# Layer 1 of a two-layer graph network summed in groups of one 128-edge chunk in place of two, with VectorE's tile numbers loaded four at a time

### What does this kernel compute?

```python
def layer0(h, src, dst, W_l, b_l, W_r):          # 6250 nodes, 106250 edges sorted by dst, 512 features
    x_l = h @ W_l.T + b_l
    agg = segment_sum(x_l[src], dst, num_segments=6250)
    deg = segment_sum(ones, dst, num_segments=6250)
    return agg / maximum(deg, 1)[:, None] + h @ W_r.T

def layer1(h, src, dst, W_self, b_self, W_neigh, b_neigh, gamma, beta):
    msg = h[dst] @ W_neigh.T + b_neigh
    neigh = segment_sum(msg, src, num_segments=6250)     # the other way round: gathered by dst, summed by src
    deg = maximum(segment_sum(ones, src, num_segments=6250), 1)
    x = h + relu(h @ W_self.T + b_self + neigh / deg[:, None])
    return layernorm(x) * gamma + beta

x = layernorm(x + layer0(x, ...))
x = layernorm(x + layer1(x, ...))
```

### Which lines change?

Layer 1's groups become one chunk each. The count of groups is rounded up to a multiple of 32, which gives 896 groups and 896 chunks. VectorE makes one addition for each chunk, and TensorE starts and stops a PSUM sum for each chunk. The list of PSUM pairs is now 16 long for the 16 buffers and ends with pair 1, so that around its end a pair comes back after two groups in place of three. The loads of tile numbers stand together, four ahead of four additions, and the places (`where`), the list and the arrays of indices of layer 1 are 896 wide. Layer 0 keeps its 464 groups of two chunks.

```diff
@@ -32,8 +32,8 @@
     EC = -(-(-(-E // P)) // U) * U
     EFULL, EREST = E // EC, E - E // EC * EC
 
-    GROUP = (2, 2)
-    GROUPS = [-(-(-(-E // (P * g)) + T - 1) * g // U) * U // g for g in GROUP]
+    GROUP = (2, 1)
+    GROUPS = [-(-(-(-E // (P * g)) + T - 1) * g // n) * n // g for g, n in zip(GROUP, (U, 2 * U))]
 
     assert all((E + T * (P * g - 1)) // (P * g) <= n for n, g in zip(GROUPS, GROUP))
     CHUNKS = [n * g for n, g in zip(GROUPS, GROUP)]
@@ -124,7 +124,7 @@
 
         g_idx = [sb(f"g_idx{l}", [P, CHUNKS[l]], i32) for l in range(2)]
         g_loc = [sb(f"g_loc{l}", [P, CHUNKS[l]], f32) for l in range(2)]
-        g_tile = [sb(f"g_tile{l}", [1, CHUNKS[0]], i32) for l in range(2)]
+        g_tile = [sb(f"g_tile{l}", [1, CW], i32) for l in range(2)]
         dst_next = g_idx[1][:, 0:EC]
         past = g_loc[1][0:T, :]
         idx_ring = sb("idx_ring", [P, 2 * U], i32)
@@ -136,7 +136,7 @@
         HB = 4
         apart = sb("apart", [P, 2 * HB, P], f16)
         row_unit = sb("row_unit", [P, 1], f32)
-        PAIR = [0, 1, 2, 0, 1, 2, 0, 1]
+        PAIR = [0, 1, 2, 0, 1, 2, 0, 1, 2, 0, 1, 2, 0, 1, 2, 1]
         G1 = GROUP[1]
         assert len(PAIR) * G1 == U and CHUNKS[1] % (2 * U) == 0
 
@@ -644,7 +644,7 @@
                 dve.wait_ge(s["cscol"], 1)
                 V.tensor_copy(cs_col[:], ps[0:T, 6, 0:1]).then_inc(s["cscp"], 1)
                 dve.wait_ge(s["cscp"], 1)
-                V.tensor_scalar(past, iota_chunk[0:T, :], cs_col[:, 0:1], None, ALU.is_ge).then_inc(s["past"], 1)
+                V.tensor_scalar(past, iota_chunk[0:T, 0:CHUNKS[1]], cs_col[:, 0:1], None, ALU.is_ge).then_inc(s["past"], 1)
                 link(V.tensor_scalar(base[:], cs_col[:], float(P * g), None, ALU.mult))
                 link(V.scalar_tensor_tensor(start_i, ahead, base[:, 0:1], count_of, ALU.add, ALU.subtract))
                 link(V.tensor_scalar(part_i, start_i, 7, 6, ALU.arith_shift_right, ALU.logical_shift_left))
@@ -838,10 +838,13 @@
                 V.tensor_scalar(loc_ring[:, slot * H:slot * H + H], g_loc[1][:, ds(j * H, H)], -1.0, None, ALU.mult)
                 V.tensor_copy(idx_ring[:, slot * H:slot * H + H], g_idx[1][:, ds(j * H, H)]).then_inc(s_idx, 1)
 
-            def add_group(i, q):
+            def load_tile(i, q):
+
+                return dve.value_load(g_tile[1][0:1, ds(2 * len(PAIR) * i + q, 1)], min_val=0, max_val=T - 1)
+
+            def add_group(i, q, tile):
 
                 n = 2 * len(PAIR) * i + q
-                tile = dve.value_load(g_tile[1][0:1, ds(n, 1)], min_val=0, max_val=T - 1)
                 dve.wait_ge(s_acc, group0(1) + n)
                 dve.wait_ge(s_mm, chunk0(1) + G1 * (n + 1))
                 pair = PAIR[q % len(PAIR)]
@@ -855,11 +858,13 @@
                     b = G1 * q // H
                     if G1 * q % H == 0 and not (last and b >= 2):
                         hand_batch(2 * U // H * i + b + 2, (b + 2) % 4)
+                    if q % HB == 0:
+                        tiles = [load_tile(i, q + k) for k in range(HB)]
                     if q % len(PAIR) == 2 and beside[q // len(PAIR)] is not None:
                         add_beta(beside[q // len(PAIR)])
                     if q % len(PAIR) == len(PAIR) - 1 and side[q // len(PAIR)] is not None:
                         evict(side[q // len(PAIR)])
-                    add_group(i, q)
+                    add_group(i, q, tiles[q % HB])
 
             for layer in range(2):
                 iters = CHUNKS[layer] // U
```

### Where does the old version spend its time?

The page is one execution under the profiler, slowest core; times in us unless marked ns, Lnnn a source line. Parts: engine busy times, 40 slices in busy tenths (PEclk is TensorE's granted clock), DMA queues, the critical chain, the costliest instruction groups (busy, mean ns, idle before and its releaser), DMA issues.

```text
span 3148.4 us, 57167 instructions
## 1 busy us (share of the span) xinstructions
PE 2626.8 (83%) x11696; PEld 1185.0 (38%) x11696; DVE 2037.3 (65%) x4780; ACT 1307.2 (42%) x3568; POOL 1997.7 (63%) x2069
## 2 busy tenths in 40 slices
PE   4288999999999999999998677777776777776996
PEld 2033444444444444454554222222232223221443
DVE  7898999999999999955555333333333333332798
ACT  3502444444444444422222344444444433432576
POOL 0476777777777777600000777777777777775676
PEclk9599999999999999999999888989889998865999
DMA  5677777777777777733333888888888888878675
GB/s 191 216 212 213 207 203 206 207 205 208 205 206 205 206 207 205 200 97 102 106 103 101 260 250 246 254 245 250 247 250 248 249 246 251 234 211 157 212 247 204
DMA packets 236727, 650.93 MB, mean 207 GB/s; under 512 B 38792, under 2 KB 39622, under 8 KB 236676
## 3 DMA queue, kind: packets, MB, share of 16 engines
q0 software_dynamic: 148480, 488.56, 55.7%
q1 hardware_dynamic: 87716, 160.50, 15.2%
q10 hardware_dynamic: 480, 1.28, 0.2%
HBM read 573.05 MB, written 77.13 MB: 207 GB/s over the span
## 4 chain that ended last, share of the span: by engine, by line
PE 49%; DMA 20%; issue 11%; DVE 10%; POOL 5%; DVEq 2%; ACT 2%; POOLq 0%; ACTq 0%; SPq 0%
PE ps L988 47%; DMA rows<-table,idx_ring 8%; DMA flat<-table,idx_ring 8%; POOL rows L505 3%; DVE onehot L763 1%; POOL flat L505 1%; DVE where L797 1%; DMA table<-rows 1%; DMA edges<-table,idx_ring 1%; DVE acc L776 1%; DVE spot L791 1%; DVEq L770 1%; PE ps L1163 1%; PE ps L1166 1%; DMA g_loc<-table,idx_ring 1%
## 5 line engine op out<-in xcount | busy, mean ns | idle before, releaser
L988 PE MATMUL ps<-rows,onehot 128*128 128x512 f16 x4176 | 888.0, 329 | 267.1 <-DMA rows<-table,idx_ring 171.7
L489 POOL DMA_INDIRECT rows<-table,idx_ring x928 | 897.7, 967 | 301.1 <-PE ps L988 166.0
L850 DVE TENSOR_TENSOR acc<-acc,ps 128x513 f32 x464 | 319.8, 689 | 796.1 <-PE ps L988 793.5
L988 PE MATMUL ps<-where,put 128*128 128x464 f16 x3328 | 786.4, 358 | 27.4 <-ACT put L1264 27.2
L988 PEld LDWEIGHTS ps<-rows,onehot 128*128 128x128 bf16 x4176 | 383.7, 102 | 801.9 <-DMA rows<-table,idx_ring 168.0
L1263 ACT ACTIVATE put<-spot,flat 128x128 f16<-128x128 f16 x832 | 324.5, 390 | 678.0 <-DVE spot L791 545.9
L505 POOL DMA_INDIRECT rows<-table,idx_ring x464 | 439.3, 947 | 169.1 <-issue 104.5
L988 PE MATMUL ps<-w_b,flat 128*128 128x512 f32 x784 | 415.5, 643 | 0.0
L797 DVE TENSOR_SCALAR where<-iota_chunk,hi_ring 128x928 f16<-128x928 f16 x832 | 394.0, 474 | 0.0
L988 PEld LDWEIGHTS ps<-where,put 128*128 128x128 f16 x3328 | 263.5, 96 | 300.1 <-DVE where L797 28.1
L776 DVE TENSOR_TENSOR acc<-acc,ps 128x513 f32 x464 | 317.3, 684 | 48.5 <-issue 31.2
(11 more groups left out here) (205 smaller groups left out, 2518.7 us busy)
## 6 DMA issues: line engine op xcount, KB each, us to landing
table<-rows SPq DMA_DIRECT2D x98, 257.0 KB, 3.9
rows<-table,idx_ring POOLq DMA_INDIRECT x1392, 3.8
h_scratch<-rows SPq DMA_DIRECT2D x49, 256.0 KB, 2.0
flat<-h_scratch SPq DMA_DIRECT2D x49, 256.0 KB, 5.0
hb_scratch<-spot SPq DMA_DIRECT2D x49, 256.0 KB, 3.9
u_scratch<-flat SPq DMA_DIRECT2D x49, 256.0 KB, 3.8
rows<-h_scratch SPq DMA_DIRECT2D x49, 256.0 KB, 3.1
flat<-hb_scratch SPq DMA_DIRECT2D x49, 256.0 KB, 3.6
```

What stands on the lines that cost most here:

```text
L489: nc.gpsimd.indirect_dma_start(out=rows[:, k % GB, :], out_offset=None, in_=tables[layer][:, :], in_offset=bass.IndirectOffsetOnAxis(ap=id ...
L850: V.tensor_tensor(tile_acc, tile_acc, part, ALU.add).then_inc(s_acc, 1)
L988: return nc.tensor.matmul(*args, skip_group_check=True, **kw)
```

### What were the times without the change?

| | |
|---|---|
| timed runs of the kernel | 3157.73, 3159.76, 3159.88 us |
| median of the timed runs | 3159.76 us |
| span of the profiled execution, first to last instruction | 3148.4 us |
| mean granted TensorE clock over the span | 0.923 |
| busy share of the span | PE 83%, DVE 65%, POOL 63%, ACT 42% |
| chain that ended last | PE 49%, DMA 20%, issue 11%, DVE 10%, POOL 5% |

### What happened to the run time?

New time over old: 1.0653, so slower.

The kernel became slower: 3365.64 us median of four runs (3365.00 to 3365.95) against 3158.74 us, the median of four runs of the kernel before, a ratio of 1.0653 with a 95% interval from 1.0638 to 1.0668. The prediction was 3115 us.

What follows compares the result with a forecast made beforehand. The prediction took GpSimd's gathers to bound layer 1: 32 fewer at 1.254 us save 40 us, and layer 0's narrower matmuls 5 us. The sum of 45 us gave 3115 us, with a range of 3102 to 3138.

Steps and rivals of the forecast that it cites:

- the price of the loads: Layer 1, VectorE: a load shows a gap of 0.47 us at most; four chunks just fit, 5.2 against 5.0 us at worst.
- other work: Layer 1, VectorE: about 0.6 us for four chunks, beside four additions of 2.8 us and four loads.
- the loads would overlap the additions: Layer 1, VectorE: loads overlap; even four one after another would just fit, 5.2 against 5.0 us at worst.
- the way to the other side: Layer 1: loads don't overlap, TensorE and VectorE wait in turn over PSUM pairs; 1.35 us per chunk, about 3200 us; slower 0.07.
- sixteen buffers absorb the jitter: Layer 1: sixteen buffers even out the jitter while VectorE's four chunks fit the 5.0 us of their gathers; no separate size.
- The gathers as the bound: Layer 1: GpSimd itself bounds the gathers, 1.254 us from one to the next; 32 fewer are 40 us fewer.
- Layer 0's placing: Layer 0: four matmuls 448 wide in place of 464; 5 us gained of the 22 TensorE's columns alone would allow.

### Why was the prediction wrong?

**The main cause.** The four register loads that stand together keep VectorE from adding for 2.6 us after each fourth addition, and with one-chunk groups there is no slack for that: four additions and four loads take 6.0 us, four gathers 5.0 us. The loads alone, moved back to stand one ahead of each addition, give 3110.6 us in place of 3365.6, so their place costs 255 us, more than the 207 us of the whole change. With one load in place of four the kernel took 3110.4 us, so it is the loads that cost the time, and where they stand decides it.

**The step that failed: the price of the loads.** The prediction took a load at 0.47 us at most, from a gap before one addition in layer 0, and set four additions, four loads and some other work at 5.2 us "at worst" (its terms add up to 5.3) against the 5.0 us of four gathers. That was called a fit and was none: 5.2 us for four chunks make 1165 us for 896, so layer 1 would have gained nothing. Its other work, put at about 0.6 us, is 0.4 us by the window before (VectorE's 140.08 us of 400, less two additions for each four chunks), and even with 0.4 the sum is 5.0 us and leaves no slack.

The gap of 0.47 us is what is left of a load after most of it ran beside the instruction before it, and then the addition's own register work; it is no price of a load. In the trace before, the steps of that load run from 1308.72 to 1309.40 us, while the instruction ahead of the addition ends only at 1309.18 us. In VectorE's queue a load with its register work takes 0.71 us, and four in a row took 2.75 us (2309.89 to 2312.64 us). The additions were taken at their own 0.69 us; one after another they begin 0.92 us apart, since each waits for the one before it and then has 0.23 us of register work and issue. Four chunks thus take 3 x 0.92 us and the 3.28 us over the block of loads, 6.04 us.

The price of a load could be had from the trace before. The source line view of the loads there has, on the rows of VectorE's queue,

```profile
L844 DVEq FUSED_REGOPS  x880: 53/190/190, 1724.9 to 2916.1; - x176
L844 DVEq TENSOR_LOAD <-g_tile x464: 299/305/1010, 1724.5 to 2915.8; - x155
```

0.305 us for a load and 0.19 us for the larger of its register steps, 0.50 us without its smaller steps and the pauses between them; with these it is 0.71 us there too (one runs from 2309.23 to 2309.94 us). At 0.71 us the prediction's own sum would have been 6.2 us, clear of the 5.0. That this is also what four chunks took (4 x 1.544 us) is luck, as that sum has the additions too short and hides nothing. The spacing of 0.92 us could not be read there: with nothing between them, no two additions of layer 1 begin closer than 1.29 us before. Busy time shows none of this work, as queue instructions are not counted.

**That the loads would overlap the additions.** The prediction counted on this and named its failing only as the way to the other side. It is true for one load and false for four. With each load ahead of its own addition the additions can follow 1.01 us apart, hardly more than the 0.92 without a load between them. Four together hide behind the one addition that is running, and then nothing is left in VectorE to run. The Trainium skill's page Perfetto Trace Analysis, sections "Sequencer-only Instruction (DRAIN, etc)" and "DVE / Act Engine Instruction (TENSOR_ADD, Activation, etc)", says that the sequencer hands an engine instruction on and is free, but carries out one of its own to the end before it reads the next. The trace agrees, if a register load is taken as one of the sequencer's own, as its rows on the queue suggest: the loads begin 0.25 us into an addition of 0.69 us, and follow each other 0.71 us apart, each begun after the steps of the one before.

**That sixteen buffers absorb the jitter.** They do absorb waits that come and go; with four loads together VectorE lacked 1 us in every 5, all through the stage, and no ring covers that. GpSimd's waits for buffers grew from 77 to 275 us in layer 1.

**The way to the other side that the prediction named.** It put the slow case at 3200 us, from 1.35 us for each chunk, by loads that don't overlap together with PSUM pairs that come back too soon. The first half was right and its size was not (1.544 us for each chunk); the second half was not the cause: with two PSUM pairs in place of three the kernel took 3379.5 us, 14 us more.

**The gathers as the bound, 40 us for 32 fewer.** Right, where VectorE keeps up: with the loads one by one, 896 gathers took 1123.2 us against 1162.7 for 928, 39.5 us less at 1.255 us each, and the kernel took 3110.6 us, 0.985 of the kernel before. So the smaller groups do bring about what was forecast when the loads are not gathered, and the loads' place takes five times as much away.

**Layer 0's placing, 5 us from narrower matmuls.** Mis-sized: layer 0's gathers took 1192.3 us before and 1190.8 us after (the source line views, before and then after), 1.5 us less.

```profile
L489 POOL DMA_INDIRECT rows<-table,idx_ring x928: 940/946/1466, 134.4 to 1326.7; - x186
```

```profile
L489 POOL DMA_INDIRECT rows<-table,idx_ring x928: 942/946/1449, 138.5 to 1329.3; - x186
```

The narrower matmuls themselves took 764.5 us in place of 786.4, the 22 us that their columns allowed, and TensorE's busy time fell from 391.5 to 385.9 of 400 us. But the gathers still came 1.285 us apart in place of 1.286, and the stage kept its length. That the gathers hold it there is argued from this; no run tested it.

### What carries over to other kernels?

Register loads on an engine's queue are work of that engine that its busy share does not show: price them from the queue's rows, and add the spacing of dependent instructions, not their length, before a finer grain is called affordable. Spread such loads so that each has a running instruction to hide behind; gathered in a block they stop the engine, and whether that matters is decided by the slack in that stage: none was lost where four additions had 10 us (groups of two chunks, loads four together: 3158.0 us, as before), 255 us where they had 5. An engine that is half idle can still set the pace, and the chain of waits, not the busy time, tells it.

### What did the runs show of the hardware?

- On VectorE, loading one number into a register and making it fit for an address took 0.71 us of queue time in these kernels (0.30 us for the load itself), one load after the other; additions of 0.69 us, each waiting for the one before, began 0.92 us apart, and 1.01 us apart with one load between them.
- TensorE's mean granted clock in layer 1 (2200 to 2600 us; 1.00 is 2.4 GHz and 0.50 is 1.2 GHz, and a mean between them a mix of the two) was 0.92 before, 0.80 after, when TensorE was busy for 263 of 400 us in place of 285, and 0.89 with the loads one by one. That the lower clock comes from the slower pace and is not its cause is argued from the chain of the slow kernel, where from 1740 to 2840 us line 843's loads hold 35% and TensorE's matmuls 13%, and from the loads alone bringing most of it back; no run changed the clock by itself.
